# A graph network on one core: places of edges by two digits and by column, a pass of its own for the plain sums, and four tiles per product

**Profiler page.** How to read it: one execution, slowest core, us unless ns; L and a number is a source line. 1 busy time by engine, 2 the same in 40 slices (tenths; PEclk the granted TensorE clock), 3 DMA queues, 4 the chain that set the end, 5 groups by cost and what they waited for, 6 DMA issues and landing times. The chain is left out here.

```text
span 33335.2 us, 544551 instructions
## 1 busy us (share of the span) xinstructions
PE 20515.9 (62%) x139272; PEld 8830.7 (26%) x139272; DVE 10580.6 (32%) x16070; ACT 10378.6 (31%) x27656; POOL 18336.2 (55%) x18855
## 2 busy tenths in 40 slices
PE   5556311111111999899989989998998999211111
PEld 3333200101101333333333333333333333101101
DVE  7665200000000444344344434443443444000000
ACT  0003201001001555455445545554554555101001
POOL 5882476574673664366066426615651662574673
PEclk8778655555555999999999999999999999555555
DMA  2114322222222333233233323323332332122222
GB/s 65 23 23 145 90 41 39 40 41 37 41 41 37 84 84 77 62 84 84 61 78 84 79 60 84 84 64 75 84 81 58 85 84 70 37 41 37 41 41 36
DMA packets 5284518, 2084.98 MB, mean 63 GB/s; under 512 B 4443107, under 2 KB 5028299, under 8 KB 5280836
## 3 DMA queue, kind: packets, MB, share of 16 engines
q1 hardware_dynamic: 4251184, 1592.54, 19.6%
q0 software_dynamic: 603136, 315.16, 6.7%
q10 hardware_dynamic: 430032, 175.29, 1.9%
HBM read 1533.08 MB, written 536.12 MB: 62 GB/s over the span
## 5 line engine op out<-in xcount | busy, mean ns | idle before, releaser
L699 POOL DMA_INDIRECT sb_xg<-node_rows,sb_idx x17248 | 16309.7, 946 | 13020.8 <-DMA sb_idx<-sb_src_c 7619.4
L823 PE MATMUL banks<-sb_spread,sb_eh_sb 128*128 128x512 f32 x23808 | 11823.6, 619 | 107.8 <-DMA sb_eh_sb<-eh 89.7
L778 DVE TENSOR_TENSOR sb_spread<-sb_xs,banks_p 128x2048 f32<-128x2048 f32 x2976 | 6720.0, 2286 | 9408.6 <-DMA sb_xs<-gathered_rows 6785.2
L888 ACT ACTIVATE sb_g<-banks 128x512 f32<-128x512 f32 x11904 | 6967.6, 597 | 5794.4 <-PE banks L823 5751.4
L803 PE MATMUL banks_s<-sb_mask,sb_xs 128*32 128x16 f32 x43648 | 991.4, 202 | 9194.7 <-DMA sb_xs<-gathered_rows 9194.7
L882 ACT ACTIVATE sb_s<-banks_s 32x32 f32<-32x32 f32 x10912 | 2055.7, 188 | 10677.5 <-PE banks_s L803 10257.5
L823 PEld LDWEIGHTS banks<-sb_spread,sb_eh_sb 128*128 128x128 f32 x23808 | 4044.7, 189 | 4884.2 <-issue 4154.9
L760 DVE TENSOR_TENSOR sb_mask<-sb_meta_t,sb_node 128x128 f32<-128x128 f32 x2728 | 787.9, 289 | 10504.1 <-PE banks_s L803 10370.0
L811 PE MATMUL banks_p<-sb_g,sb_en 128*32 128x256 f32 x47616 | 3796.8, 391 | 3.9 <-ACT sb_pj L897 3.9
L803 PEld LDWEIGHTS banks_s<-sb_mask,sb_xs 128*32 128x32 f32 x43648 | 719.5, 128 | 9432.5 <-issue 8608.6
L293 POOL DMA_INDIRECT slots<-sb_rows,sb_slot_u x1600 | 2024.3, 1265 | 725.2 <-issue 715.1
(11 more groups left out here) (201 smaller groups left out, 8888.0 us busy)
## 6 DMA issues: line engine op xcount, KB each, us to landing
sb_eh_sb<-eh SPq DMA_DIRECT2D x1488, 512.0 KB
sb_xs<-gathered_rows SPq DMA_DIRECT2D x21824, 16.0 KB, 1.7
sb_xg<-node_rows,sb_idx POOLq DMA_INDIRECT x17248, 2.4
gathered_rows<-sb_xg SPq DMA_DIRECT2D x2156, 128.0 KB, 1.7
eh<-sb_eh_sb ACTq DMA_DIRECT2D x248, 512.0 KB
parts<-sb_part ACTq DMA_DIRECT2D x2728, 16.0 KB, 1.6
sb_g<-parts SPq DMA_DIRECT2D x44, 992.0 KB
slots<-sb_zeros SPq DMA_DIRECT2D x16, 2294.0 KB, 45.8
```

The costliest lines, as they stand in the source:

```text
L699: nc.gpsimd.indirect_dma_start(m.xg[h][:, t * D:(t + 1) * D], None, m.node_dram, bass.IndirectOffsetOnAxis(ap=m.idx[h][:, t:t + 1], axis=0 ...
L778: V.tensor_tensor(m.spread[q], m.xs[h].rearrange("s (t i) -> s t i", i=D)[:, tiles, :].unsqueeze(3) .broadcast_to([P, TS, D, WN]), m.mask_ ...
L823: mm(m.ps_g[:, t % 4, :], m.eh[h][:, t * K:(t + 1) * K], m.spread[t // TS][:, t % TS, :, :], start=True, stop=True).then_inc(g_done, 1)
L888: nc.scalar.activation(m.g[h // 2][:, :, (h % 2) * TC + t, :], m.ps_g[:, t % 4, :].rearrange("k (i n) -> k i n", n=WN), copy).then_inc(g_s ...
```

**Timings so far.**

| what | value |
|---|---|
| time, median of 3 runs | 33394.66 us (33393.11 to 33394.86) |
| the profiled execution's own time | 33337.04 us |
| its span | 33335.2 us |
| TensorE matmul busy | 20515.9 us (62%) |
| GpSimd busy | 18336.2 us (55%) |
| VectorE busy | 10580.6 us (32%) |
| ScalarE busy | 10378.6 us (31%) |

**Reference program.**

```python
for _ in range(3):                                   # layer 0
    out = clip(segment_sum(norm[:, None] * out[row], col) * 0.9 + 0.1 * y, 0, 1)
...
w_e = (relu(e_feat @ en1_w.T + en1_b) @ en2_w.T + en2_b).reshape(-1, 32, 32)
for _ in range(6):                                   # layer 1
    agg = segment_sum(einsum('ei,eio->eo', out[src], w_e), dst) + conv_bias
    h = out = gru_cell(relu(agg), h, ...)
...
agg = segment_sum((x * norm_src)[src], dst)          # layer 2, then @ weight, relu
...
out = segment_sum(ew[:, None] * x[row_f], col_f)     # layer 3
```

**Modification.** In `count_windows` the counts are kept for 16 groups of columns, and the window numbers and their high digits are transposed and stored to DRAM. `scatter_rows` takes an edge's place from a running start, picked by the high digit with a product and by the low digit with a multiplication and a sum, plus the number of earlier edges of the same window in its own column, counted by one comparison with `accum_out`. The five passes without edge matrices run in a new `plain_pass`: ScalarE prefetches indices, stores gathered rows and counts what has landed; SyncE fetches a batch when the count covers its last row; VectorE copies the sums. In all passes the sums of four tiles are one product of 128 x 64, of which the diagonal blocks are copied. In the pass with edge matrices the 16 matmuls of a batch's share stand together after the fourth tile.

```diff
 def scatter_rows(nc, m, attr):
+            def compare(i, half, h):
...
+                onehots(nc, m.now_hi[h], m.whi[:, c], m.iota, ST, HI).then_inc(hots, 1)
...
+                onehots(nc, m.now_lo[h], m.wlo[:, c], m.iota, ST, LO).then_inc(hots, 1)
+                dve.wait_ge(win_in[h], i * 32 + 32)
+                V.tensor_scalar(m.hot_t[h], m.whi_row[h], m.pcol[0:HI, 0:1], None, ALU.is_equal).then_inc(hots, 1)
+                dve.wait_ge(win_ready, half + 1)
+                for t in range(ST):
+                    e = slice(t * EQ, (t + 1) * EQ)
+                    V.scalar_tensor_tensor(m.same[h][:, e], m.win_row[h][:, e], m.win_now[h][:, t:t + 1],
+                                           m.before[0:EQ, 0:EQ], ALU.is_equal, ALU.mult,
+                                           accum_out=m.ahead[h][:, t:t + 1]).then_inc(compared, 1)
+
+            def place(i, half, h):
+                step = Chain(dve, own, half * 10 + 20)
+                dve.wait_ge(based, half + 1)
+                V.tensor_tensor(m.picked[h], m.ps_base[h].rearrange("q (t l) -> q t l", l=LO), m.now_lo[h],
+                                ALU.mult).then_inc(taken, 1)
...
                 for h in range(2):
-                    pe.wait_ge(srchot, i * 4 + h * 2 + 2)
+                    half = i * 2 + h
+                    pe.wait_ge(hots, half * 5 + 15)
+                    pe.wait_ge(started, half + 1)
+                    pe.wait_ge(taken, half + 1)
+                    for t in range(ST):
+                        low = slice(t * LO, (t + 1) * LO)
+                        b = mm(m.ps_base[h][:, low], m.hot_t[h][:, t * EQ:(t + 1) * EQ], m.start_sb[h][:, low],
+                               start=True, stop=True)
+                    b.then_inc(based, 1)
+                    for t in range(ST):
+                        low = slice(t * LO, (t + 1) * LO)
+                        a = mm(m.ps_start[:, low], m.now_hi[h][:, t, :], m.now_lo[h][:, t, :], start=False, stop=False,
+                               skip_group_check=True)
+                    a.then_inc(added, 1)
...
-                        mm(now, m.others[0:EQ, 0:EQ], m.ring[(r + 6) % 8], start=False, stop=False,
-                           skip_group_check=True)
-                        mm(now, m.ones_b[0:EQ, 0:EQ], m.ring[(r + 7) % 8], start=False, stop=False,
-                           skip_group_check=True)
-                        mm(now, m.earlier[0:EQ, 0:EQ], m.ring[r % 8], start=False, stop=True,
-                           skip_group_check=True).then_inc(ranked, 1)
...
 def edge_pass(nc, m, weight, after, edge_matrices=False):
...
-                for t in range(TC):
-
-                    a, j = t // 4, t % 4
-                    s = mm(m.ps_s[D * j:D * (j + 1), a * WN:(a + 1) * WN], m.xs[h][:, t * D:(t + 1) * D],
-                           m.mask[h][:, t, :], start=True, stop=True)
+                for a in range(TC // 4):
+
+                    s = mm(m.ps_s[:, a, :, :], m.xs[h][:, a * P:(a + 1) * P], m.mask[h][:, 4 * a:4 * a + 4, :],
+                           start=True, stop=True)
                 s.then_inc(summed, 1)
...
-                    if t == 1 and h % 2 == 0:
+                    if t == TS - 1 and h % 2 == 0:
                         pe.wait_ge(g_sb, n * TC + 4)
                         pe.wait_ge(pj_sb, n + 2)
-                    if t % 2 == 1:
-                        first = (h % 2) * D // 2 + 2 * (t - 1)
-                        last = group(range(first, first + 4), 1 - h // 2)
-                    if t == TC - 1 and h % 2 == 1:
-                        last.then_inc(grouped, 2)
+                    if t == TS - 1:
+                        first = (h % 2) * D // 2
+                        last = group(range(first, first + D // 2), 1 - h // 2)
+                        if h % 2 == 1:
+                            last.then_inc(grouped, 2)
...
+def plain_pass(nc, m, weight, after):
...
+        @block.scalar
+        def _(act):
+            def prefetch(i, n, h):
+
+                wait_after_first(act, got[h], i * GT)
+                act.dma_start(m.idx[h], m.src_c[:, bass.ds(n * TC, TC)]).then_inc(idx_in[h], 16)
+
+            def keep(i, n, h):
+                act.wait_ge(got[h], i * GT + GT)
+                act.dma_start(m.xg_dram[:, bass.ds(n * TC * D, TC * D)], m.xg[h]).then_inc(put[h], 16)
+                act.wait_ge(put[h], i * 16 + 16)
+                act.sem_inc(landed, 1)
+
+            skewed(act, (prefetch, 0), (keep, 2), bodies=JBODIES)
+
+        @block.sync
+        def _(sp):
+            def fetch(i, n, h):
+                rows = rows_of_batch(nc, m, i, h)
+                sp.wait_ge(summed, n + 1)
+                hold(sp, held_sp)
+                sp.wait_ge(landed, ((rows[TC - 1] >> 3) & 255) + 1)
+                hold(sp, held_sp)
+                for t in range(TC):
+                    sp.dma_start(m.xs[h][:, t * D:(t + 1) * D],
+                                 m.xg_dram[:, bass.ds(rows[t] * D, D)]).then_inc(loaded[h], 16)
+
+            def store(i, n, h):
+                sp.wait_ge(out_sb, n + 2)
+                hold(sp, held_sp)
+                sp.dma_start(m.part_dram[bass.ds(n * TC * WN, TC * WN), :], m.part[h]).then_inc(stored[h], 16)
+
+            skewed(sp, (fetch, 0), (store, 4))
...
     with nc.Fori(0, STEPS0):
-        edge_pass(nc, m, 1, m.fold)
+        plain_pass(nc, m, 1, m.fold)
```

More of the change, by code:

```diff
@@ L51 @@
 HT, HBODIES = 40, 20
+RT = ET // 16
 FULL = NODES // NM
@@ L173, in count_windows @@
 def count_windows(nc, m):
-    with phase(nc, "hots", "counted", "stored", "filled") as (block, hots, counted, stored, filled):
+    with phase(nc, "hots", "counted", "stored", "filled", "turned", "copied") as (
+            block, hots, counted, stored, filled, turned, copied):
         @block.vector
@@ L186, in _ @@
             nc.vector.tensor_copy(m.count[:, :], m.ps_count).then_inc(hots, 1)
+            dve.wait_ge(hots, 4 * HBODIES + 1)
+            nc.vector.tensor_reduce(m.total[:, :], m.count.rearrange("h (g l) -> h l g", l=LO), AX,
+                                    ALU.add).then_inc(hots, 1)
         @block.tensor
         def _(pe):
-            nc.tensor.matmul(m.ps_count, m.zero_b[0:1, 0:HI], m.zero_b[0:1, 0:LO],
-                             start=True, stop=False, skip_group_check=True).then_inc(counted, 2)
+            for k in range(8):
+                if k >= 4:
+                    pe.wait_ge(copied, k - 3)
+                digit = m.win if k < 4 else m.whi
+                for j in range(4):
+                    c = (k % 4) * 4 + j
+                    mm = nc.tensor.transpose(m.ps_g[0:RT, k % 4, j * EQ:(j + 1) * EQ], digit[:, c * RT:(c + 1) * RT],
+                                             m.ident[0:EQ, 0:EQ])
+                mm.then_inc(turned, 1)
+            for g in range(2):
+                half = slice(g * P, (g + 1) * P)
+                mm = nc.tensor.matmul(m.ps_count[:, half], m.zero_b[0:1, 0:HI], m.zero_b[0:1, 0:P],
+                                      start=True, stop=False, skip_group_check=True)
+            mm.then_inc(counted, 2)
             with pe.Fori(0, HBODIES) as i:
@@ L213, in _ @@
             sp.wait_ge(stored, 32)
-            sp.wait_ge(filled, 16 * OC)
+            sp.wait_ge(filled, 16 * OC + 32)
 def place_windows(nc, m):
-    with phase(nc, "placed", "numbered", "kept") as (block, placed, numbered, kept):
+    with phase(nc, "placed", "scanned", "split_up", "numbered", "kept") as (
+            block, placed, scanned, split_up, numbered, kept):
         @block.vector
@@ L253, in _ @@
             dve.sem_inc(numbered, 1)
+            dve.wait_ge(split_up, 32)
+            for g in range(1, ST):
+                do(V.tensor_tensor(m.starts[:, g * LO:(g + 1) * LO], m.starts[:, (g - 1) * LO:g * LO],
+                                   m.count[:, (g - 1) * LO:g * LO], ALU.add))
         @block.sync
         def _(sp):
+            sp.wait_ge(scanned, 1)
+            sp.dma_start(m.row_dram.unsqueeze(0), m.first_slot[0:1, :]).then_inc(split_up, 16)
+            sp.wait_ge(split_up, 16)
+            sp.dma_start(m.starts[:, 0:LO], m.row_dram.rearrange("(h l) -> h l", l=LO)).then_inc(split_up, 16)
             sp.wait_ge(numbered, 1)
@@ L278, in _ @@
                 for h in range(2):
+                    half = i * 2 + h
+                    sp.wait_ge(compared, half * ST + ST)
+                    hold(sp, held_sp)
+                    sp.wait_ge(hots, half * 5 + 5)
+                    hold(sp, held_sp)
+                    part = bass.ds(half * ST * EQ, ST * EQ)
+                    sp.dma_start(m.win_row[h], m.win_rows[part].unsqueeze(0).broadcast_to([EQ, ST * EQ])).then_inc(
+                        win_in[h], 16)
+                    sp.dma_start(m.whi_row[h], m.whi_rows[part].unsqueeze(0).broadcast_to([HI, ST * EQ])).then_inc(
+                        win_in[h], 16)
                     wait_after_first(sp, scattered[h], i * 16 * ST)
@@ L301, in _ @@
```

(189 more changed lines are left out.)

104 lines of the change are left out of this document (46 added, 58 removed).

**Predicted.** It took GpSimd to pace the scatter, the gather and a tail the plain passes, TensorE the edge passes. From 33394.7 us, plus 20, minus 1275 and 520, it gave about 31610 us, between 31150 and 32200.

**Outcome.**

| | before | after |
|---|---|---|
| time, median | 33393.89 us (33393.11 to 33394.86) | 31925.71 us (31914.89 to 31931.26, 4 runs) |
| span of the profiled execution | 33335.2 us | 31913.1 us |
| TensorE matmul busy | 20515.9 us | 19780.2 us |
| VectorE busy | 10580.6 us | 11242.8 us |
| GpSimd busy | 18336.2 us | 18387.4 us |

A forecast was written before the change was run, and what follows sets the result against it.

The forecast's parts named there:

- The plain passes: Five passes without edge matrices: bound by the gather at 1960 us, then a tail; fetching by count saves 255 us each, 1275 in all.
- 30 us of tail: Plain passes: what stays of the 287 us between the last gather and the reading back of the parts.
- SyncE keeps up: Plain passes: late tiles ask for 8 rows in at least 6.6 us, and a fetch costs SyncE about 5.5.
- The scatter: Scatter stage: GpSimd's 1600 indirect stores fill some 2510 us, path unmoved; transposes and spread of counts add about 20 us ahead.
- The passes with edge matrices: Six edge passes: bound by TensorE, 22.2 us per two batches; net 0.7 us per pair over 744 pairs saves 520 us.
- the lump: Edge passes, TensorE: 32 small matmuls together take 1.9 us against 2.3 in four groups; 0.6 to 0.9 us per batch go.
- The sums of four tiles in one product: Edge passes: four instructions loading full weights take 0.55 us against 0.25 for sixteen narrow ones, so 0.3 more.
- The wait for `sb_pj`: Edge passes: the wait, 0.63 us per pair, keeps its end and loses the 0.57 us group that hid part of it.

**Why the range held, and which step of the prediction missed.**

**The main cause.** The kernel became 1468 us faster mainly because the five plain passes no longer fetch their last 52 batches behind the gather. A tile needs an earlier row than its own number, and a fetch that waits for the count of landed rows runs beside the gather. The tail, from the last indirect load to the reading back of the sums, went from 287 us to 45 per pass, 1210 us of the 1422 by which the two traces differ. With this wait alone put back to the batch number, the kernel took 33282 us, only 85 us less than the kernel before on the same chip. The tail was then 322 us, longer than the 287 of before, because SyncE now also stores the sums.

**The plain passes: right in what bounds them, and partly by luck in the number.** The prediction took the gather to last 1960 us before and after and kept 30 us of tail, which made 255 us per pass, 1275 in all. Measured are 260 us per pass and 1299 in all. But the tail is 45 us, 15 more than it kept, and the gather itself became shorter by 18 us, from 1978 to 1960, which was in no term; the two nearly cancel. It was right that SyncE keeps up: it took 5.9 to 6.4 us a batch, not 5.5, with a gather that was estimated to ask for one in 6.6 us at the fastest.

**The scatter: right on what bounds it, wrong in that nothing is lost there.** The prediction had 20 us more ahead of the scatter's stores, for transposes and the spread of the counts. In the stores themselves it had no change, at best a few long ones made shorter. Up to the first pass, 56 us more were measured. About 9 us lie ahead of the first indirect store and about 10 behind the last. The other 37 us lie in the stores, whose mean went from 1265 to 1288 ns: 72 of 1600 took over 1.6 us before, 172 after. Before, 71 of the 72 ran beside VectorE's one-hot comparison `sb_hot_shi`. After, 95 of the 172 ran beside the new comparison `sb_hot_t`, and the others beside `sb_hot_shi` and `sb_hot_slo`. No run took one of them away, so this is what the two traces show, not a tested cause. The Trainium skill's page "SBUF — State Buffer", section "SBUF: two separate sides", has VectorE and GpSimd share a pair of ports, and one of them holds it for a whole instruction, where the VectorE instruction runs in a two-port mode or has two inputs in SBUF while GpSimd reads SBUF. A store that starts at 1522.79 beside `sb_hot_shi` (1522.26 to 1524.05) agrees with that: with 1.19 us, as its neighbours take, counted from the end of `sb_hot_shi`, it would end at 1525.24, and it ended at 1525.11.

**The passes with edge matrices: this step failed.** The prediction said "The six edge passes are bound by TensorE, 22.2 us per two batches". That was true of the last 52 of 248 batches. In the first 196 the pair of batches took 22.37 us, paced by the gather, and the gather by SyncE's order: the indices of the next batch are issued behind the fetch and a 512 KB load, reach GpSimd some 4.0 us later, and GpSimd idles some 214 us per pass for them. Over 2000 us of such a gather SyncE waited 665 us for the gather and never for TensorE. The two limits were 0.16 us apart, and the busy share of TensorE (2080 of 2184 us) hid the second. The forecast of 520 us, 0.7 per pair over all 744 pairs, became 189: TensorE's gain of 1.27 us appeared in only 26 pairs of 124 per pass, 198 us, and none of it in the other 98. One reordering shows it. With the index loads one batch earlier against SyncE's stores and fetches, the changed kernel took 31058 us, ratio 0.9308 against 0.956, the pair 20.94 us in all batches, and SyncE waited mostly for TensorE. The same reordering of the kernel before brought 116 us.

**The sizes within that step.** The prediction's terms do not give its 0.7 us per pair. Its gain of "0.6 to 0.9 us per batch", less 0.3 per batch for the sums and 0.57 per pair for the longer wait, is 0.03 to 0.63.

The gain comes from the 32 small matmuls of a batch that stand in one lump in place of four groups of eight. Two kernels, both with the earlier index loads, differ in this alone: with four groups 32095 us, with the lump 31058, which is 1036 us or 1.39 per pair. From the first large matmul of a batch to the next fold (the product that follows the batch's matmuls) it is 9.89 us with four groups and 8.98 with the lump, so the lump is worth 0.91 us per batch, at the upper end of the range. Each change between matmuls of 128 x 128 and those of 128 x 32 costs time beyond both: the kernel with four groups takes 2.49 us for each four large and eight small instructions, where the long stretches would give about 2.24 (1.79 + 0.45, at 0.447 us for a large one and 0.056 for a small one). The Trainium skill's page "TensorEngine Tiling (Array Packing)", section "Key Properties", says that a change of the tiling mode drains the engine. The 0.25 us between 2.49 and 2.24 agree with that.

The sums of four tiles in one product were priced too high: 0.3 us per batch against 0.07, since with sums by tile again only 90 us went. The neighbours of the narrow sums give back most of the difference. The wait for `sb_pj`, ScalarE's copy of the group sums, was read rightly: its end stayed, and without a group to hide it, it grew from 0.63 to 1.04 us per pair, 0.41 us where 0.57 were forecast. The measured terms, 1.82 less 0.13 and 0.41, give 1.28 us per pair, and the pair behind the gather shows 1.27. So TensorE gained more than was forecast, and most of it could not be seen under the gather.

**The sum.** The forecast of 31610 us lies 316 us below the measured 31926. Its terms, 20 - 1275 - 520, give 31620, so 10 us are a slip of the sum. By the traces 331 us are the passes with edge matrices (520 forecast, 189 measured), 36 the stages ahead of the first pass and 10 the stretches between passes, and 24 come back from the plain passes. The two profiled executions lie 1422 us apart and the medians 1468, which takes 46 us back. The range to 32200 held the time because it had room for edge passes that bring nothing, though the prediction named no second limit in them.

**What to carry to other kernels.**

Where an engine is busy for 95% of a stage, look at the stretches of that stage apart: a pair that takes 22.37 us with the gather and 22.21 without it names a second limit 0.7% away, and that limit is all that a faster engine can gain there. Where one sequencer both feeds a gather and serves what follows it, issue the small load that feeds the gather one turn earlier: that reordering was worth 116 us before TensorE was made faster and some 840 us after. Idle time in front of that load does not tell by itself that it comes too late, since a full buffer further down delays it too; look at what the sequencer waits for. A fetch that waits for the count that it really needs can run beside its producer, and here it was the larger part of the gain.

**What the runs showed of the hardware that was not expected.**

Matmuls of 512 columns in a row start every 0.45 us, but cost 0.48 us each (1.92 for four) where a group of eight narrow ones follows every fourth. Sixteen matmuls of 128 x 16 take 0.25 us in the rows and four of 128 x 64 take 0.48, but beside the sixteen the engine's previous instructions take 0.10 us longer and the next ones 0.05, so that the difference of 0.23 us is worth only 0.07 us per batch. And an index load that stands 0.56 us behind a 512 KB load in the same sequencer reached GpSimd 4.0 us after its issue. In the plain passes of the kernel before, where no such load stands ahead of it, the 19 index loads for which GpSimd waited within a gather reached it 1.7 to 2.1 us after their issue. No run takes the 512 KB load away from the passes with edge matrices, so how much of the difference is its doing is not shown.
